# Soft mixture of experts, dispatch: another order of TensorE's work within a tile

**Profiler page.** One profiled execution on the slowest core, in us unless ns is written; L12 is line 12 of the kernel. 1 busy time (PEld: TensorE's weight loads), 2 busy tenths in 40 slices (PEclk: granted clock), 3 DMA queues, 4 the chain that ended last, 5 costly groups with the idle time before them and its releaser, 6 DMA issues. The chain is left out here.

```text
span 1428.7 us, 29160 instructions
## 1 busy us (share of the span) xinstructions
PE 1277.8 (89%) x11355; PEld 871.1 (61%) x11355; DVE 920.7 (64%) x2230; ACT 709.3 (50%) x1513; POOL 376.4 (26%) x429
## 2 busy tenths in 40 slices
PE   4789999799789999799999988898986788799999
PEld 3432333345547677577777776777764344488888
DVE  6378888413587777599888878878775887400011
ACT  1336555432224443588888865667654233343410
POOL 6400000000057775456666640000000333200000
PEclk9889999959989999899999999999998999999999
DMA  3252221200023324434343542122004100077821
GB/s 95 76 142 56 60 51 40 70 14 1 26 65 120 124 84 146 145 116 127 105 130 102 150 108 69 43 57 60 23 1 167 47 0 1 1 250 281 280 89 45
DMA packets 99284, 127.40 MB, mean 89 GB/s; under 512 B 24589, under 2 KB 87804, under 8 KB 94956
## 3 DMA queue, kind: packets, MB, share of 16 engines
q1 hardware_dynamic: 97612, 123.96, 28.1%
q0 software_dynamic: 1536, 1.59, 0.4%
HBM read 89.06 MB, written 37.88 MB: 89 GB/s over the span
## 5 line engine op out<-in xcount | busy, mean ns | idle before, releaser
L1773 POOL TENSOR_SCALAR r_grD<-gr 32x192 f32<-32x192 f32 x192 | 101.5, 529 | 101.4 <-DVE gr L1667 53.3
L700 ACT ACTIVATE PT<-bank 128x1024 f32<-128x1024 f32 x96 | 94.3, 1022 | 59.8 <-PE bank L580 59.1
L641 DVE TENSOR_REDUCE mx<-bank 128x1 f32<-128x512 f32 x176 | 110.1, 681 | 12.5 <-PE bank L563 12.2
L1504 PE MATMUL bank<-r_grD,ek 128*128 128x256 f32 x384 | 101.0, 399 | 0.0
L2499 DVE TENSOR_TENSOR eo_all<-bank,m_b2s 128x768 f32<-128x768 f32 x8 | 7.7, 958 | 142.3 <-PE bank L2460 142.3
L2491 ACT ACTIVATE x_g<-bank,m_b1s 128x128 f32<-128x128 f32 x192 | 51.4, 400 | 75.7 <-PE bank L2442 75.7
L1504 PEld LDWEIGHTS bank<-r_grD,ek 128*128 128x128 f32 x384 | 68.4, 191 | 9.5
L2375 POOL TENSOR_SCALAR m_xs<-m_xs 128x256 f32<-128x256 f32 x4 | 2.5, 629 | 261.4 <-DVE m_xs L2279 260.3
L1717 ACT ACTIVATE r_t<-r_xh,r_cd 128x64 f32<-128x64 f32 x192 | 70.1, 427 | 0.7
L1495 PEld LDWEIGHTS bank<-gr,r_A 128*128 128x128 f32 x384 | 48.3, 193 | 33.5 <-DVE gr L1667 31.4
L2384 POOL TENSOR_TENSOR m_cw<-m_E,m_f 128x1024 f32<-128x1024 f32 x16 | 45.1, 2818 | 80.2 <-DVE m_f L2320 55.7
(11 more groups left out here) (375 smaller groups left out, 3274.9 us busy)
## 6 DMA issues: line engine op xcount, KB each, us to landing
wb<-in_m_w SPq DMA_DIRECT2D x32, 1152.0 KB, 5.8
k_d<-p_krows SPq DMA_DIRECT2D x48, 256.0 KB, 2.8
ek<-k_d SPq DMA_DIRECT2D x32, 384.0 KB
tgt<-c_d SPq DMA_DIRECT2D x33, 196.0 KB
c_d<-p_rows SPq DMA_DIRECT2D x32, 196.0 KB, 2.8
g_d<-gr SPq DMA_DIRECT2D x32, 192.0 KB
o_G<-g_d SPq DMA_DIRECT2D x32, 192.0 KB, 3.0
qk_d<-a_parts SPq DMA_DIRECT2D x24, 192.0 KB, 2.8
```

The costliest lines, as they stand in the source:

```text
L641: v.tensor_reduce(mx[u % 2][:, j // 4, j % 4:j % 4 + 1], slot(f"A{u}.{j}"), AX.X, ALU.max).then_inc(*dve.did(f"max{u}.{j}"))
L700: a.activation(PT[kt % 2][:, 2 * hp:2 * hp + 2, :], STB[s % 2][:, :, :], ACT.Exp, scale=DH ** -0.5)\
L1504: last = t_.matmul(SP_[g][:, i * B * E1:(i + 1) * B * E1], ek[r][:, p, :], grD[g][:, i, :, :].rearrange("p b e -> p (b e)"), start=False, ...
L1773: last = g_.tensor_scalar(grD[g][rr, :, b, :], b3(gr[j % RING][rr, cols(g)]), 0.0, None, ALU.bypass)
```

**Starting point.**

- time, median of 3 runs: 1419.72 us (1418.35 to 1420.31)
- span of the profiled execution: 1428.7 us
- TensorE busy: 1277.8 us (89%)
- VectorE busy: 920.7 us (64%)
- ScalarE busy: 709.3 us (50%)
- GpSimd busy: 376.4 us (26%)

**Task.**

```python
xn = _l2norm(x, axis=2)                     # b, l, d
phin = scale * _l2norm(phi, axis=0)         # d, 32 experts, 32 slots
logits = jnp.einsum('bld,des->bles', xn, phin)
d_w = jax.nn.softmax(logits, axis=-1)                       # over the 32 slots
c_w = jax.nn.softmax(logits.reshape(b, l, E * S), axis=-1)  # over all 1024
slots = jnp.einsum('bld,bles->besd', xn, d_w)
# ... experts on the slots give eo ...
return jnp.einsum('bkd,blk->bld', eo, c_w)
```

**Modification.** Within a tile TensorE goes from logits, both halves of the transposition, slots to logits, high slots, first half, low slots, second half. GpSimd multiplies the combine weights in two halves with a semaphore step each. The two transpositions of x for the next batch, which followed one tile's slots, follow the logits of two successive tiles. ScalarE's list is reordered to fit.

```diff
-        turn_at = lambda i: i // TB + 1 if i % TB == 1 and i // TB + 1 < B else None
+        turn_at = lambda i: (i // TB + 1, i % TB - 1) if i % TB in (1, 2) and i // TB + 1 < B else None
...
+                def turn_weights(n, hf):
+                    t_.wait_ge(*pool.at(f"cw{n}.{hf}"))
+                    free_c(f"cT{n}.{hf}")
+                    for j in range(4):
+                        last = t_.transpose(CB[:, j * P:(j + 1) * P], cw[n % 2][:, (4 * hf + j) * P:(4 * hf + j + 1) * P], ident[:, :])
+                    last.then_inc(*pe.did(f"C{n}.{hf}"))
...
                     if i < TILES:
                         logits(i)
+                    if b:
+                        turn(*b)
                     if n >= 0:
-                        for hf in range(2):
-                            t_.wait_ge(*pool.at(f"cw{n}"))
-                            free_c(f"cT{n}.{hf}")
-                            for j in range(4):
-                                last = t_.transpose(CB[:, j * P:(j + 1) * P], cw[n % 2][:, (4 * hf + j) * P:(4 * hf + j + 1) * P], ident[:, :])
-                            last.then_inc(*pe.did(f"C{n}.{hf}"))
-                        slots(n)
-                    if b:
-                        for kc in range(KC):
-                            turn(b, kc)
+                        slots_hi(n)
+                        turn_weights(n, 0)
+                        slots_lo(n)
+                        turn_weights(n, 1)
...
-                            if i >= 2 and hf == 0:
-                                v.wait_ge(*pool.at(f"cw{i - 2}"))
+                            if i >= 2:
+                                v.wait_ge(*pool.at(f"cw{i - 2}.{hf}"))
...
                     n, b = i - 2, turn_at(i)
-                    for hf in range(2):
...
+                    if b:
+                        turned(*b)
                     if i < TILES:
...
+                        exps(i, 0)
+                    if n >= 0:
+                        weights_out(n, 0)
+                    if i < TILES:
+                        exps(i, 1)
+                        exp_of_max(i)
+                    if n >= 0:
+                        if n % TB == TB - 1:
+                            slots_out(n)
+                        weights_out(n, 1)
...
-                    if n >= 2:
-                        g.wait_ge(*pe.at(f"C{n - 2}.1"))
-                    g.tensor_tensor(e3(cw[n % 2][:, :]), e3(Ed[n % 2][:, :]), bc(f[n % 2][:, :]), ALU.mult).then_inc(*pool.did(f"cw{n}"))
+                    for hf in range(2):
+                        if n >= 2:
+                            g.wait_ge(*pe.at(f"C{n - 2}.{hf}"))
+                        g.tensor_tensor(e3(cw[n % 2][:, sl(hf)]), e3(Ed[n % 2][:, sl(hf)]), bc(f[n % 2][:, 16 * hf:16 * hf + 16]), ALU.mult)\
+                            .then_inc(*pool.did(f"cw{n}.{hf}"))
```

More of the change, by code:

```diff
@@ L2151, in moe_dispatch @@
                 pe_names += [f"L{i}.0", f"L{i}.1"]
+            if b:
+                pe_names.append(f"T{b[0]}.{b[1]}")
+                act_names.append(f"xT{b[0]}.{b[1]}")
+            if n >= 0:
+                pe_names += [f"C{n}.0", f"S{n}", f"C{n}.1"]
             for hf in range(2):
-                if n >= 0:
-                    pe_names.append(f"C{n}.{hf}")
-                    act_names.append(f"cT{n}.{hf}")
                 if i < TILES:
                     act_names.append(f"E{i}.{hf}")
[L2158 to L2161, removed]
-            if b:
[L2163 to L2166, removed]
+                    if hf:
+                        act_names.append(f"ex{i}")
+                if n >= 0 and hf and n % TB == TB - 1:
+                    act_names += [f"sl{n // TB}.{k}" for k in range(3)]
+                if n >= 0:
+                    act_names.append(f"cT{n}.{hf}")
         pe, dve, act = (Steps(sem(x), names) for x, names in (("m_pe", pe_names), ("m_dve", dve_names), ("m_act", act_names)))
-        pool = Steps(sem("m_pool"), [f"cw{n}" for n in range(TILES)])
+        pool = Steps(sem("m_pool"), [f"cw{n}.{hf}" for n in range(TILES) for hf in range(2)])
         cbank = [x for x in act_names if x[:2] in ("cT", "xT")]
@@ L2214, in logits, with slots_hi @@
                                 last.then_inc(*pe.did(f"L{i}.{hf}"))
-                def slots(n):
+                def slots_hi(n):
                     t = n % TB
@@ L2222, in slots, with slots_lo @@
                         t_.matmul(SB_[hf], xs_of(n)[:, 0:P], dw[n % 2][:, sl(hf)], start=(t == 0), stop=(t == TB - 1), skip_group_check=True)
+                def slots_lo(n):
+                    t = n % TB
                     for c in range(2):
@@ L2344, in _, with weights_out, exps @@
                 roots(1, slice(TB, TILES))
+                def weights_out(n, hf):
+                    a.wait_ge(*pe.at(f"C{n}.{hf}"))
+                    a.activation(cT[:, n, 4 * hf:4 * hf + 4, :].rearrange("p c n -> p (c n)"), CB, ACT.Copy)\
+                        .then_inc(*act.did(f"cT{n}.{hf}"))
+                def exps(i, hf):
+                    a.wait_ge(*dve.at(f"sub{i}.{hf}"))
+                    a.activation(Ed[i % 2][:, sl(hf)], Ed[i % 2][:, sl(hf)], ACT.Exp).then_inc(*act.did(f"E{i}.{hf}"))
@@ new lines, in exp_of_max, with slots_out @@
+                def exp_of_max(i):
+                    a.wait_ge(*dve.at(f"dm{i}"))
+                    a.activation(dm[i % 2][:, :], dm[i % 2][:, :], ACT.Exp).then_inc(*act.did(f"ex{i}"))
+                def slots_out(n):
+                    a.wait_ge(*pe.at(f"S{n}"))
+                    bb = slice(n // TB * S2, (n // TB + 1) * S2)
+                    for hf in range(2):
+                        a.activation(sl_hi[:, 16 * hf:16 * hf + 16, bb], e3(SB_[hf]), ACT.Copy).then_inc(*act.did(f"sl{n // TB}.{hf}"))
+                    a.activation(sl_lo[:, :, bb], e3(SB_[2]), ACT.Copy).then_inc(*act.did(f"sl{n // TB}.2"))
@@ L2355, in _ @@
-                    if i < TILES:
[L2356 to L2366, removed]
+                    if b:
+                        turned(*b)
```

**Predicted.** TensorE was to become dispatch's bound: 16 x 6.95 = 111 us, plus 3 for transpositions of x and 2.5 each at tile 5 and tail, 119 against about 132 us. Forecast 1407 us, range 1401.5 to 1412.

**After the run.** Faster: a run takes 1.7% less time than it did.

The changed kernel takes 1395.91 us (median of 4 runs, 1394.16 to 1396.57) against 1419.84 us (1418.35 to 1420.31): 23.9 us less, ratio 0.9829 with a 95% interval of 0.9816 to 0.9843. It is faster than the predicted range.

The account below looks back on a forecast made before the run.

Parts of the forecast that it names:

- TensorE would become the bound, with VectorE close behind: In dispatch, about 6.95 us a tile remain for TensorE, while VectorE needs 6.5 us from first maximum to end of dw.
- the gain reaches the end: The experts behind dispatch are TensorE-bound (20.00 of 20 us busy), so the 13 us gained carry through to the end.
- The two waits of 2.5 us, at tile 5 and at the tail: Some 2.5 us where x is turned before VectorE has scaled it, and some 2.5 us for the last dw.
- The sum, 16 tiles of 6.95 us: Last sixteen dispatch steps: 111 us, plus transpositions of x and two waits, 119 us against about 132, 13 us less.
- The two named waits: TensorE's idling before the weight transpositions: 12.5 us for ScalarE's eviction of the shared bank, 7.8 us for GpSimd's weights.
- The feared slow side: Late transposition delays exponentials, sums and next dw; every tile settles at 8.9 us, 1430 us in all; slower 0.03.

**Why the prediction was right in its direction and too small in its size.**

**Main cause of the 23.9 us.** Before, tiles of 7.71 and 8.4 us took turns, held by a loop over two tiles that is worked out below, and two limits lay close under that: TensorE's own list with its wait for the eviction in it, 7.71 us, and a loop through VectorE and GpSimd, 7.63 us once the list was shortened, in which VectorE's subtraction overwrites the buffer that GpSimd still multiplies from. The order shortens the first, the halves the second, and either alone stops at the other. New order without halved combine weights: tiles of 7.63 us, the subtraction of VectorE waiting 1.27 us for GpSimd (1410.3 us with x turned over two tiles; with x turned in one piece 7.05 or 7.63 us and 1417.9 us, where the two tiles with the turning rose from 10.24 to 14.20 and 12.24 us and took back most of the gain). Halves without the new order: 7.71 us on each tile (1416.4 us). Both: 6.74 us (1403.4 us with x still turned in one piece). Turning x over two tiles does the rest (1395.9 us). In traces dispatch went from 157.1 us, in that trace of the kernel before in which it began at the same time as in the changed one, to 141.3 us by order and halves together and to 135.5 us with the turning: 15.8 and 5.8 us, where order or halves alone gave 3.2 and 3.7 us. Order and turning without the halves came to 145.6 us. TensorE's and ScalarE's new orders were not run apart from each other.

**That TensorE would become the bound, with VectorE close behind: right.** TensorE was predicted full, with VectorE needing about 6.5 us a tile. TensorE is busy 20.00 of 20 us in mid-dispatch, and the waits ahead of the weight transpositions fell from 20.2 to 0.6 us. VectorE is close indeed: in the steady tiles it waits 0.18 to 0.64 us for the logits, and in others 0.17 to 0.41 us for GpSimd. With GpSimd's multiplication in one piece and a third buffer for the exponentials the waits for GpSimd are gone and the tile takes 6.73 us as well, so TensorE's list is what sets it.

**That the gain reaches the end: right.** From the experts' first multiplication to the end the program took 182.8 us before and after.

**The two waits of 2.5 us, at tile 5 and at the tail: right in size.** TensorE waited 2.68 us for VectorE's scaling of x and 2.74 us at the tail, there for the last `dw` but one.

**The sum, 16 tiles of 6.95 us: this step failed.** A gain of 13 us was forecast. The traces show 21.6 us in dispatch: 17.2 us from the third tile's logits to the end (132.3 to 115.1 us), where the sum had 13, and 4.3 us ahead of them, which the sum left out (the start of dispatch, below).

The last two of the sixteen steps have no logits, which are some 3 us (2.95 us from the first logits to the second in a trace of before), so the term was about 6 us too large. The 6.95 us were the old tile less the 0.78 us that the trace shows as its wait. A tile in the new order takes 6.74 us, 0.2 us less than that, some 3 us over 14 tiles. Half of the 0.2 us is the order itself: logits behind a transposition take 1.88 us and behind low slots 1.98 us, before the change too (at 1146.98 and 1154.59 us); the rest was not separated.

```profile
1100.81 1.98 PE L2221 MATMUL bank<-m_dw,m_xs 128*128 128x512 f32 x4 [2.31 <-DVE m_dw L2328]
1123.84 0.63 PE L2195 MATMUL bank<-ident,m_xs 128*128 128x128 f32 x4 [2.68 <-DVE m_xs L2284]
1200.63 3.20 PE L2221 MATMUL bank<-m_dw,m_xs 128*128 128x512 f32 x4 [2.74 <-DVE m_dw L2328]
```

These are TensorE's longest waits from the third tile's logits to the end of dispatch. Against the two savings stand waits that the sum lacked, 2.31 us for the first `dw` and 0.56 and 0.42 us at two later tiles, and 1.7 us of lower clock at the tail (high slots 3.20 and transpositions 1.06 us, where 1.98 and 0.60 are usual): 119 - 6 - 3 + 2.3 + 1.0 + 1.7 = 115.0 us. From the third tile's logits to the last transposition the forecast was 119 us; it took 115.1 us (1094.97 to 1210.05). Differences of less than 1 us, in the transpositions of x and in the two waits of 2.5 us, are left out of this.

**The start of dispatch was left out of the sum.** From dispatch's first multiplication to the third tile's logits it took 20.7 and 22.7 us in the two traces of before, and takes 18.4 us after; the 22.7 us compare best, as the first logits were as slow there as after (3.58 and 3.57 us). Before, these logits stood behind the second transposition of x, which idled 3.19 us for ScalarE; the change puts the logits first. In the kernel before:

```profile
1110.83 0.77 PE L2196 MATMUL bank<-ident,m_xs 128*128 128x128 f32 x4 [3.19 <-ACT m_xT L2340]
```

**The two named waits, gone as forecast, but not one by one.** The prediction named the waits ahead of the transpositions, 12.5 us for ScalarE and 7.8 us for GpSimd, and took both as gone without asking which part of the change removes which; read as two separate savings they mislead. The order alone took 1417.9 us, the halves alone 1416.4. The old waits of 0.63 to 1.08 us for GpSimd, on every other tile, came from a loop over two tiles: logits, maxima and what follows on VectorE, GpSimd's multiplication, transposition, slots, and the logits after the next. In the kernel before:

```profile
1171.96 2.82 POOL L2384 TENSOR_TENSOR m_cw<-m_E,m_f 128x1024 f32<-128x1024 f32 x1 [5.66 <-DVE m_f L2320]
1174.83 0.66 PE L2243 MATMUL bank<-ident,m_cw 128*128 128x128 f32 x4 [0.63 <-POOL m_cw L2384]
...
1192.68 0.66 PE L2243 MATMUL bank<-ident,m_cw 128*128 128x128 f32 x4 [0.64 <-POOL m_cw L2384]
1197.41 1.98 PE L2206 MATMUL bank<-m_phi,m_xT 128*128 128x512 f32 x4
```

From the logits to the first maximum it is 3.08 us (1163.45 to 1166.53), to the end of the multiplication 8.25 us (to 1174.78), to the transposition 0.05 us, and from a transposition to the next logits 4.73 us (1192.68 to 1197.41): 16.11 us by these rows, and two tiles took 8.41 + 7.71 = 16.12 us. With the halves that loop is shorter, and TensorE's list of 7.71 us is reached at once, so the halves alone buy 0.35 us a tile.

**The feared slow side did not come.** A late first transposition was to delay the exponentials and lock tiles at 8.9 us. In the steady tiles after the change TensorE has no wait for ScalarE; ahead of the weight transpositions there is one in all of dispatch, 0.56 us, in tile 6.

The timed difference is 23.9 us (22.3 to 26.1 by the interval of the ratio) and the traces give 21.6 us; where the remaining 2.3 us lie stays open.

**What to carry to other kernels.**

Where two engines both stand near the tile's period, removing one's wait buys only the step down to the other: list, for each candidate, the engine's own list and each loop through shared buffers, and take the largest after the change. A buffer that is read late by a slow engine and rewritten early by a fast one closes such a loop; releasing it in halves and adding a third buffer were worth the same here, from 145.6 us of dispatch with the multiplication in one piece and two buffers to 135.5 and 135.4 us. The Trainium skill, in Perfetto Trace Analysis, section Optimization Strategy, says that the same gap repeating on the engine that should be full can mean too few buffers for the next tile. The trace with GpSimd's multiplication in one piece under the new order agrees, with 0.42 us on TensorE tile after tile, ahead of the high slots, behind 1.27 us on VectorE for the buffer. A third buffer took both from the steady tiles.

**What was not expected of the hardware.**

TensorE's clock fell behind some waits and not behind others of about the same length. After the 2.74 us wait for the last `dw` but one the granted clock was 0.50 between 1202 and 1204 us, the lower level of 1.2 GHz, and the high slots took 3.20 us in place of 1.98; behind the 2.68 us wait at tile 5 it stayed at 1.00. With x turned in one piece the same wait of 2.74 us at the tail left it at 1.00 (1214.3 to 1216.2 us) and the high slots at 1.98 us. Stretches of the kernel after:

```profile
1120.00:1126.00 6.00, 3.32 (x17) 1.90 (x17) 5.93 (x9) 1.18 (x2) 3.60 (x3) 1.00 0.01 1
1202.00:1204.00 2.00, 2.00 (x5) 0.86 (x4) 1.90 (x6) 0.00 (x0) 1.18 (x2) 0.50 0.00 0
```

Such spells make differences of a microsecond or two between traces of dispatch.
